# Layer-norm tail of a four-stage image kernel: widening products taken from the un-normalised input with centred weights, the deviation applied afterwards on 128 rows

**Trace summary.** How to read it: one execution, slowest core, us unless ns; L and a number is a source line. 1 busy time by engine, 2 the same in 40 slices (tenths; PEclk the granted TensorE clock), 3 DMA queues, 4 the chain that set the end, 5 groups by cost and what they waited for, 6 DMA issues and landing times.

```text
span 200.2 us, 12941 instructions; the slowest of 8 cores (198.5 to 200.2 us)
## 1 busy us (share of the span) xinstructions
PE 187.6 (94%) x5910; PEld 160.9 (80%) x5910; DVE 145.4 (73%) x612; ACT 100.8 (50%) x360; POOL 11.2 (6%) x23
## 2 busy tenths in 40 slices
PE   8999999898989999999999999999999999999994
PEld 6748579677878888888888889888888898888773
DVE  2699878776867777787777777877777778877421
ACT  2686674351445444445454454455554544554291
POOL 5350700000000000000000000000000000000000
PEclk9999999999999999999999999999999999999999
DMA  3980000000000000000000000000000000000001
GB/s 75 207 241 0 5 0 2 3 0 7 3 3 2 0 0 0 0 0 0 3 0 0 0 0 0 0 2 0 0 0 0 0 2 0 2 0 3 3 0 39
DMA packets 1489, 3.01 MB, mean 15 GB/s; under 512 B 288, under 2 KB 800, under 8 KB 1472
## 3 DMA queue, kind: packets, MB, share of 16 engines
q1 hardware_dynamic: 1360, 2.69, 5.4%
q10 hardware_dynamic: 112, 0.11, 0.2%
HBM read 2.60 MB, written 0.20 MB: 14 GB/s over the span
## 4 chain that ended last, share of the span: by engine, by line
PE 76%; ACT 13%; DVE 8%; issue 3%; DVEq 0%
PE image L1084 25%; PE image L1065 21%; PE sums L1099 8%; ACT ry L500 4%; ACT image L498 4%; PE image L904 3%; DVE hf L840 3%; ACT sums L506 3%; PE image L1114 3%; ACT sums L504 2%; PE image L1258 1%; PE image L950 1%; PE image L1253 1%; PE image L1036 1%; PE image L942 1%
## 5 line engine op out<-in xcount | busy, mean ns | idle before, releaser
L1065 PE MATMUL image<-hf,band 64*64 64x64 f32 x2352 | 60.9, 221 | 6.8 <-DVE hf L840 6.0
L1065 PEld LDWEIGHTS image<-hf,band 64*64 64x64 f32 x2352 | 52.0, 134 | 12.2 <-DVE hf L840 9.3
L1084 PE MATMUL image<-nf,band 64*64 64x64 f32 x2400 | 57.7, 221 | 0.8 <-DVE s L794 0.8
L1084 PEld LDWEIGHTS image<-nf,band 64*64 64x64 f32 x2400 | 52.1, 135 | 2.6 <-DVE s L794 0.9
L498 ACT ACTIVATE image<-image 128x162 f32<-128x162 f32 (+1 forms) x96 | 24.6, 256 | 41.9 <-PE image L1065 39.2
L814 DVE SCALAR_TENSOR_TENSOR rt<-image,ry 128x162 f32<-128x162 f32 (+1 forms) x96 | 26.9, 280 | 19.3 <-ACT ry L500 17.9
L1099 PE MATMUL sums<-hf,con 128*64 128x64 f32 x600 | 31.9, 234 | 0.3 <-DVE hf L833 0.2
L833 DVE SCALAR_TENSOR_TENSOR hf<-image,hf 128x128 f32<-128x128 f32 (+1 forms) x100 | 25.2, 253 | 7.0 <-PE image L1084 5.8
L840 DVE SCALAR_TENSOR_TENSOR hf<-sums,hf 128x128 f32<-128x128 f32 (+1 forms) x100 | 25.2, 253 | 6.2 <-ACT sums L506 5.5
L1099 PEld LDWEIGHTS sums<-hf,con 128*64 128x64 f32 x600 | 23.6, 136 | 5.9 <-DVE hf L833 0.6
L826 DVE SCALAR_TENSOR_TENSOR nf<-rt,ru 128x162 f32<-128x162 f32 (+1 forms) x96 | 26.9, 280 | 1.6
(11 more groups left out here) (185 smaller groups left out, 159.4 us busy)
## 6 DMA issues: line engine op xcount, KB each, us to landing
band<-in_band SPq DMA_DIRECT2D x1, 768.0 KB, 6.9
con<-in_con SPq DMA_DIRECT2D x1, 504.0 KB, 4.5
w<-in_w SPq DMA_DIRECT2D x1, 336.0 KB, 8.5
w<-in_w SPq DMA_DIRECT2D x1, 288.0 KB, 8.8
xw<-in_xw SPq DMA_DIRECT2D x1, 192.0 KB, 3.1
x<-in_x SPq DMA_DIRECT2D x1, 192.0 KB, 8.6
out<-out_t SPq DMA_DIRECT2D x2, 96.0 KB, 1.7
wqkv<-in_wqkv ACTq DMA_DIRECT2D x1, 108.0 KB, 3.3
```

The costliest lines, as they stand in the source:

```text
L1065: mm = nc.tensor.matmul(outer(out, dy, dx), band[rows, 1, c, n], square(hf[rows, j, c]), start=(n == 0), stop=(n == len(NEAR) - 1), skip_g ...
L1084: mm = nc.tensor.matmul(square(out), band[rows, 0, q, n], outer(nf[rows, j, q], dy, dx), start=(n == 0), stop=(n == len(NEAR) - 1), skip_g ...
```

**Starting point.**

- median of 3 runs: 201.96 us (201.66 to 202.21)
- the profiled execution: 202.01 us
- its span, slowest core: 200.2 us (cores 198.5 to 200.2)
- granted clock of TensorE, all cores: 0.999 to 1.000
- TensorE busy (matmul): 187.6 us, 94%
- VectorE busy: 145.4 us, 73%
- ScalarE busy: 100.8 us, 50%
- chain that ended last, by engine: PE 76%, ACT 13%, DVE 8%, issue 3%

**Reference program.**

```python
# DIM = 96, MLP_HID = 384, ITERS = 25
x = x + nnmf_conv(jnp.maximum(x_norm, EPS), Wc)      # 25 steps of two grouped convolutions
y = x.transpose(0, 2, 3, 1)                          # channels last
mu = y.mean(axis=-1, keepdims=True)
var = ((y - mu) ** 2).mean(axis=-1, keepdims=True)
yn = (y - mu) * lax.rsqrt(var + 1e-05) * g2 + b2
hid = jax.nn.gelu(yn @ w_fc1 + b_fc1, approximate=False)
y = y + (hid @ w_fc2 + b_fc2)
```

**Change tried.**

- The first weights, g2 folded in, are centred once in the kernel: a product (I - 1/96) x wf1 of 96 x 384 stands early on TensorE where three filler products stood, and ScalarE copies its result from PSUM to `wf1c`.
- The products of `widen` read `z2`, which is neither centred nor scaled, with `wf1c`, and stand directly behind `squares_mean`. The three filler products there are gone.
- The mean of the squares is made with a 96 x 128 matrix and gives 128 equal rows, and Ln and Exp work on 128 x 256 instead of 96 x 256.
- VectorE multiplies each of the six 128 x 256 results by the inverse deviation into `pre`. The two 96 x 256 products into `yn` are gone. Gelu reads `pre` from SBUF instead of PSUM.
- Adding the last bias to `z2` stands behind the six multiplications, and two of the banks for `widen` are exchanged.

```diff
-        mean_mat = sb("mean", [DIM, DIM])[:, :]
+        mean_wide = sb("mean", [DIM, 128])[:, :]
+        mean_mat = mean_wide[:, 0:DIM]
...
-        K1, K2, FILL = ((2, 0, 6), (5, 3, 7)), (1, 4), 2
+        K1, K2, FILL = ((2, 0, 3), (5, 6, 7)), (1, 4), 2
+        CENTRED = 0
...
 (ScalarE, behind the first layer norm)
+            act.wait_ge(S["k_cp"], 1)
+            nc.scalar.copy(wf1c[:, :], bank[CENTRED][0:DIM, 0:HID]).then_inc(S["k_cent"], 1)
...
-                nc.scalar.activation(sq2[:, h, :], bank[LN2[h]][0:DIM, PIX:2 * PIX], ACT.Ln, bias=LN_EPS).then_inc(S["j_ln"], 1)
+                nc.scalar.activation(rs2[:, h, :], bank[LN2[h]][:, PIX:2 * PIX], ACT.Ln, bias=LN_EPS).then_inc(S["j_ln"], 1)
...
-                nc.scalar.activation(sq2[:, h, :], sq2[:, h, :], ACT.Exp, scale=-0.5).then_inc(S["j_rs"], 1)
+                nc.scalar.activation(rs2[:, h, :], rs2[:, h, :], ACT.Exp, scale=-0.5).then_inc(S["j_rs"], 1)
...
-                    act.wait_ge(S["k_f1"], h * MT + m + 1)
-                    nc.scalar.activation(hid2[:, h, m, :], bank[K1[h][m]][:, 0:PIX], ACT.Gelu, bias=bf1[:, m:m + 1]
+                    act.wait_ge(S["k_sc"], h * MT + m + 1)
+                    nc.scalar.activation(hid2[:, h, m, :], pre[:, h, m, :], ACT.Gelu, bias=bf1[:, m:m + 1]
...
 (VectorE)
                 dve.wait_ge(S["j_rs"], h + 1)
-                nc.vector.tensor_tensor(yn[:, h, :], bank[LN2[h]][0:DIM, 0:PIX], sq2[:, h, :], ALU.mult).then_inc(S["j_yn"], 1)
-
-            for h in range(2):
-                dve.wait_ge(S["j_c"], h + 1)
+                for m in range(MT):
+                    dve.wait_ge(S["k_f1"], h * MT + m + 1)
+                    nc.vector.tensor_tensor(pre[:, h, m, :], bank[K1[h][m]][:, 0:PIX], rs2[:, h, :], ALU.mult).then_inc(S["k_sc"], 1)
+            for h in range(IMGS):
                 nc.vector.tensor_scalar(z2[:, h, :], z2[:, h, :], v(V_BF2), None, ALU.add).then_inc(S["j_zb"], 1)
...
 (TensorE, behind the first layer norm)
-            keep_busy(3, PUT[1], PIX)
+            pe.wait_ge(S["k_fold"], 1)
+            nc.tensor.matmul(bank[CENTRED][0:DIM, 0:HID], centre_mat, wf1, start=True, stop=True).then_inc(S["k_cp"], 1)
...
+            pe.wait_ge(S["k_cent"], 1)
             correlations_and_sums()
...
-                nc.tensor.matmul(bank[LN2[h]][0:DIM, PIX:2 * PIX], mean_mat, sq2[:, h, :], start=True, stop=True).then_inc(S["j_var"], 1)
+                nc.tensor.matmul(bank[LN2[h]][:, PIX:2 * PIX], mean_wide, sq2[:, h, :], start=True, stop=True).then_inc(S["j_var"], 1)
...
-                nc.tensor.matmul(bank[K1[h][m]][:, 0:PIX], wf1[:, m * 128:m * 128 + 128], yn[:, h, :], start=True, stop=True
+                nc.tensor.matmul(bank[K1[h][m]][:, 0:PIX], wf1c[:, m * 128:m * 128 + 128], z2[:, h, :], start=True, stop=True
...
             squares_mean(0)
             squares_mean(1)
-            keep_busy(3, FILL)
-            pe.wait_ge(S["k_fold"], 1)
-            pe.wait_ge(S["j_yn"], 1)
-            for m in range(MT):
-                widen(0, m)
-            pe.wait_ge(S["j_yn"], 2)
-            for m in range(MT):
-                widen(1, m)
+            for h in range(IMGS):
+                for m in range(MT):
+                    widen(h, m)
```

More of the change, by code:

```diff
@@ L251, in program @@
         sq2 = sb("sq2", [DIM, IMGS, PIX])
-        yn = sb("yn", [DIM, IMGS, PIX])
+        wf1c = sb("wf1c", [DIM, HID])
+        rs2 = sb("rs2", [128, IMGS, PIX])
+        pre = sb("pre", [128, IMGS, MT, PIX])
         bf1 = sb("bf1", [128, MT])
@@ L263, in program @@
             h_c h_zc h_sq h_var h_ln h_rs h_g h_xm h_sum h_put h_s1 h_s1r h_nx h_init rec0 r0
-            j_back j_z2 j_c j_sq j_var j_ln j_rs j_yn j_zb k_bias k_bf k_fold k_f1 k_g k_f2 k_out""".split()
+            j_back j_z2 j_c j_sq j_var j_ln j_rs j_zb k_bias k_bf k_fold k_cp k_cent k_f1 k_sc k_g k_f2 k_out""".split()
         names += [f"{n}{j}" for j in range(IMGS) for n in """rec_four rec_two ln_four ln_two y_four y_two tu_four tu_two
@@ L553, in link @@
                 dve.wait_ge(link_sem, count[0])
-            nc.vector.memset(mean_mat, 1.0 / DIM).then_inc(S["mean_made"], 1)
+            nc.vector.memset(mean_wide, 1.0 / DIM).then_inc(S["mean_made"], 1)
             dve.wait_ge(S["ld_xw"], 16)
```

**Predicted.** The prediction took TensorE to bound the tail before, with Gelu's table load as the other limit after. 201.96 us less 0.7 from earlier narrowing, all else unchanged, gave 201.3 us, 8 in 10 between 200.95 and 201.75.

**After the run.** The kernel needs nearly the same time, 0.24% less.

| | before | after |
|---|---|---|
| median of 22 runs each, us | 201.9 (201.5 to 203.25) | 201.5 (200.85 to 202.21) |
| ratio after / before | | 0.9976, 95% interval 0.9968 to 0.9985 |
| the profiled execution, us | 202.01 | 201.52 |
| its span, slowest core, us | 200.2 | 199.7 |
| granted clock in it, all cores | 0.999 to 1.000 | 1.000 |

The kernel became faster by 0.24%, which is 0.48 us of 201.9, with an interval of 0.30 to 0.65 us.

A forecast was written before the change was run, and what follows sets the result against it.

The forecast's parts named there:

- Just as: Tail: Gelu's table load does not move, so the first hidden tile is ready near 194.2 us, when TensorE has finished widening.
- The sum: Tail: widening starts near 191.4 us, takes 2.83, ends about 194.2; total forecast 201.96 - 0.7 = 201.3 us.
- TensorE alone: Tail: with the normalisation out from between, TensorE by itself could finish 0.9 us earlier.
- The term of 0.7 us: Tail: narrowing, paced by TensorE, runs from 194.2 to 197.0 us instead of ending at 197.71, a gain of 0.7 us.
- The wider mean: Tail: the wider mean, Ln and Exp keep their columns and cost the same.
- the strongest way to slower: Tail: VectorE's six multiplications from PSUM take 0.9 us each, not 0.42, giving 202.6 us; slower had chance 0.07.
- The early product: Early part: the product of 384 columns takes about as long as the 0.85 us of fillers it replaces; ScalarE's copy is free.
- The likeliest case: Whole kernel: faster by over 0.3%, chance 0.57, against same 0.36 and slower 0.07.
- that line of 0.3%: Whole kernel: the line between faster and same; the forecast lay only half a tenth of a per cent beyond it.

**Why the prediction was right, and where its sizes were off.**

The main cause: the six widening products no longer wait for the normalisation, so TensorE has them behind it when the first hidden tile comes. The tail, from the first addition into z2 to the end of the last residual addition, fell by 0.57 us, from 9.99 to 9.42 on every core. With three filler products (0.78 us) put ahead of the widening ones again and all else of the change kept, the tail took 9.87 us, so 0.45 of the 0.57 us were gone. The total time is too scattered to show this by itself.

- **What bounded the tail before.** The prediction said TensorE, over fillers, the wait for the first normalised tile, widening and narrowing. That was right. Without the last table load (Identity in the place of Gelu) the kernel before kept its tail of 9.99 us, so the load did not hold it. Without the three fillers it kept it as well, because Ln, Exp and the multiplication into the normalised tile ended at nearly the same time as the fillers.
- **What limits the gain.** The prediction said that the table load stands still and makes the first hidden tile come just as TensorE ends widening. The place was right: the chain now runs over the load of 1.28 us. "Just as" was 0.3 us off. The sum took the 2.83 us that widening had taken behind its wait. Right behind the means of squares, the six products took 2.59 us (1.73 + 0.86 in the changed kernel without the load), so TensorE is ready at 194.06 and waits 0.29 us. The narrowing products then take 2.85 us instead of 2.61. Together that is the 0.53 us by which the tail shrank further, to 8.89 us, when the load was taken out. The prediction gave TensorE alone 0.9 us; without the load it was 1.09.
- **The term of 0.7 us.** The prediction took narrowing to run from 194.2 to 197.0 us instead of ending at 197.71, a gain of 0.7 us. The tail lost 0.57. The 0.14 us between lie in the handoff: the first Gelu starts 0.03 us later into the tail, the first hidden tile is released 0.56 us after that start and not 0.5, and narrowing took 2.85 us where 2.8 was counted. The prediction showed no row for the 2.8.
- **The wider mean.** The prediction called it free. It cost 0.03 us: the two weight loads of one product together went from 0.24 us for 96 columns to 0.30 for 128, and Ln starts 2.71 us into the tail instead of 2.68. The Trainium skill states on the page "TensorE: Matmul & The Clock Gate", section "LDWEIGHTS (loading the stationary operand)", that the time of a weight load goes by its columns and not by its rows. The trace agrees: 96 rows by 128 columns took 0.30 us, and both 96 rows by 96 columns and 128 rows by 96 columns took 0.24.
- **VectorE's multiplications.** The prediction named them as the strongest way to slower, at 0.9 us each. They took 0.43 us each (1.72 for four). Left out altogether, with Gelu reading PSUM, they changed the tail by 0.03 us.
- **The early product.** The prediction called centring the weights early free, and it was: 10.67 to 10.69 us for the stretch around it in both kernels, and 10.66 to 10.68 with that part alone added to the kernel before.
- **The time.** 201.3 us was forecast, between 200.95 and 201.75, and 201.5 was measured. The likeliest case, faster by over 0.3%, did not come: 0.24% was measured, with an interval of 0.15 to 0.32%. The step that missed is the size of the 0.7 us term. With 0.57 us, or 0.28%, the forecast would have stood on the other side of that line of 0.3%. The other 0.09 us, from 0.57 to the 0.48 of the times, lie inside the interval of 0.30 to 0.65 us and have no cause shown.

The Trainium skill prices a change of function set on the page "ScalarE: Activation LUTs", section "What ACT_TABLE_LOAD costs", at about 1283 ns for the load and 1380 ns for a drain, 2.66 us in all. The load agrees with the 1.28 us of the rows. No drain stands at this place in the trace: the load starts 0.02 us behind the last Exp, and Gelu 0.01 us behind the load. By the page's 2.66 us, an estimate, the first Gelu of the kernel before would have started at 192.40 + 2.66 = 195.06 us and its first hidden tile would have come near 195.56, behind the end of widening at 195.10. ScalarE would then have set the tail in both kernels, and the reordering would have given about nothing. The tail fell by 0.57 us; the measurement decides.

**What to carry to other kernels.**

The centring of a layer norm is linear, and its scaling is one factor for each pixel. Both can therefore move behind the product that they feed: centre the weights once, and scale the result. What that is worth is not the work moved but the distance to the next limit, here the table load, which left 0.57 of 1.09 us. Before moving work out of a wait, read from the timeline when the other operand of the next step is ready, and price a run of products at the pace that they reach without gaps. When a gain is smaller than the scatter of the total time, compare one stretch on all cores that takes the same time on each.

**What the runs showed of the hardware.**

The scatter of this kernel's time lies in its start and in the 25 steps. Within one execution of the kernel before, the same code took 33.7 to 34.9 us from core to core up to the first reduction of the pooled maxima, and 142.1 to 142.9 us in the 25 steps, while the tail agreed within 0.01 us and the 10.68 us between start and steps within 0.02.

TensorE's granted clock did not fall when its fillers were dropped: in the kernel before without them TensorE idles 0.88 us ahead of widening, and from 187 to 198 us the granted clock was 1.00 on every core, its higher level of 2.4 GHz.

```profile
192.03 1.10 PE L1253 MATMUL image<-yn,w 96*128 96x256 f32 x4 [0.88 <-DVE yn L887]
```

A run of products that starts behind a wait is longer than one that follows other products. The six narrowing products took 2.85 us behind a wait of 0.29 us and 2.61 us behind the widening ones. The six widening products took 2.83 us behind their wait and 2.59 us right behind the means of squares. Both restarts cost 0.24 us.
